# Attention probabilities scaled by their sums on GpSimd instead of VectorE

**Trace summary.** How to read it: one execution, slowest core, us unless ns; L and a number is a source line. 1 busy time by engine, 2 the same in 40 slices (tenths; PEclk the granted TensorE clock), 3 DMA queues, 4 the chain that set the end, 5 groups by cost and what they waited for, 6 DMA issues and landing times.

```text
span 1286.4 us, 14257 instructions; the slowest of 8 cores (1268.7 to 1286.4 us)
## 1 busy us (share of the span) xinstructions
PE 930.1 (72%) x4528; PEld 421.2 (33%) x4528; DVE 822.1 (64%) x740; ACT 346.4 (27%) x884; POOL 21.9 (2%) x44
## 2 busy tenths in 40 slices
PE   1969997987706666699999987975564747573655
PEld 0424443433303333344444433432121313231222
DVE  3536425688779999966666761356565756566564
ACT  2536644645405555533333230000000000000000
POOL 1111000000000000000000000000000000000000
PEclk9979998988959999999999997988687888687777
DMA  9999203899886888899999995499999999989895
GB/s 222 262 259 228 73 32 109 297 300 334 305 291 238 293 293 295 290 310 336 330 327 310 318 323 182 133 314 292 294 295 331 307 295 307 312 285 307 274 316 201
DMA packets 82329, 347.93 MB, mean 270 GB/s; under 512 B 9152, under 2 KB 9408, under 8 KB 63824
## 3 DMA queue, kind: packets, MB, share of 16 engines
q1 hardware_dynamic: 67280, 319.75, 74.0%
q0 software_dynamic: 5760, 10.49, 5.5%
q10 hardware_dynamic: 9216, 16.78, 4.4%
HBM read 349.08 MB, written 8.39 MB: 278 GB/s over the span
## 4 chain that ended last, share of the span: by engine, by line
DMA 36%; PE 28%; DVE 24%; issue 9%; ACT 2%; SPq 1%; DVEq 1%; ACTq 0%; PEldq 0%; POOLq 0%
DMA ring<-s 21%; PE ps L709 13%; DMA baseB<-s 9%; DVE baseA L279 8%; DVE baseA L263 5%; PE ps L634 5%; PE ps L725 4%; DVE baseB L263 4%; DMA kh<-x 3%; PE ps L747 2%; DVE small L361 2%; DMA cb_s<-cb 2%; ACT ps L461 1%; DMA baseA<-s 1%; PE ps L562 1%
## 5 line engine op out<-in xcount | busy, mean ns | idle before, releaser
L279 DVE SCALAR_TENSOR_TENSOR baseA<-ring,small,baseA 128x1024 f32<-128x1024 f32 x128 | 164.3, 1284 | 125.8 <-DMA ring<-s 120.6
L263 DVE SCALAR_TENSOR_TENSOR baseB<-ring,small,baseB 128x2048 f32<-128x2048 f32 x56 | 131.6, 2349 | 39.0 <-DMA ring<-s 37.6
L279 DVE SCALAR_TENSOR_TENSOR baseA<-baseB,small,baseA 128x1024 f32<-128x1024 f32 x96 | 123.3, 1285 | 41.9 <-DMA baseB<-s 36.1
L263 DVE SCALAR_TENSOR_TENSOR baseA<-ring,small,baseA 128x2048 f32<-128x2048 f32 x54 | 126.8, 2348 | 29.2 <-DMA ring<-s 28.1
L577 PE MATMUL ps<-wv_s,xn 128*128 128x512 bf16 (+1 forms) x304 | 73.7, 386 | 34.2 <-DVE kh L312 32.2
L505 ACT ACTIVATE wq_s<-ps,small 112x128 bf16<-112x128 f32 (+1 forms) x152 | 53.3, 362 | 88.2 <-DVE small L361 88.2
L709 PE MATMUL ps<-xn,gm 128*128 128x512 bf16 x320 | 72.1, 390 | 0.6 <-ACT qy L516 0.6
L738 PE MATMUL ps<-qy,wq_s 128*128 128x512 bf16 x256 | 59.5, 392 | 15.0 <-DMA wq_s<-wo 11.5
L747 PE MATMUL ps<-xn,ring 128*128 128x512 bf16 x160 | 43.0, 436 | 35.4 <-DVE ring L279 35.4
L658 PE MATMUL ps<-xn,wq_s 128*128 128x512 bf16 x256 | 66.9, 411 | 0.0
L634 PE MATMUL ps<-xn,qy 128*128 128x512 bf16 x256 | 63.7, 396 | 3.8 <-ACT ps L461 2.5
(11 more groups left out here) (121 smaller groups left out, 1276.9 us busy)
## 6 DMA issues: line engine op xcount, KB each, us to landing
ring<-s SPq DMA_DIRECT2D x126, 1024.0 KB, 7.0
ring<-s SPq DMA_DIRECT2D x128, 512.0 KB, 6.6
baseB<-s SPq DMA_DIRECT2D x128, 512.0 KB, 6.4
kh<-x SPq DMA_DIRECT2D x32, 512.0 KB, 8.8
baseA<-s SPq DMA_DIRECT2D x32, 512.0 KB, 7.1
baseA<-s SPq DMA_DIRECT2D x8, 1024.0 KB, 9.1
baseB<-s SPq DMA_DIRECT2D x8, 1024.0 KB, 9.6
wq_s<-xt ACTq DMA_DIRECT2D x32, 256.0 KB, 9.1
```

The lines of the kernel that those rows point to most:

```text
L263: v.scalar_tensor_tensor(dst, block1(n), s(S_G + e), base1[p % 2], op0=ALU.mult, op1=ALU.add).then_inc(S["v_merge"], 1)
L279: v.scalar_tensor_tensor(dst, ring2[n % 4], s(S_G + e), base2[g % 2], op0=ALU.mult, op1=ALU.add).then_inc(S["v_merge"], 1)
```

**Timings so far.**

- time, median of 3 runs: 1292.02 us (1289.35 to 1299.41)
- the profiled execution: 1288.07 us, span of the slowest core 1286.4 us
- TensorE busy: 930.1 us, 72% of the span
- VectorE busy: 822.1 us, 64%
- ScalarE busy: 346.4 us, 27%
- GpSimd busy: 21.9 us, 2%
- HBM read: 349.08 MB
- chain that ended last: DMA 36%, TensorE 28%, VectorE 24%, issue 9%

**Computes.**

```python
xn = layernorm(x)                                   # x: (4, 4096, 1024)
# attention, 8 heads of 128, window of 16 keys back
q, k = rms_norm(xn @ wq), rms_norm(xn @ wk); v = xn @ wv
scores = einsum('bhqd,bhkd->bhqk', q, k) / sqrt(128) + bias   # -1e9 outside the window
y = softmax(scores) @ v
attn = y @ wo
# feed-forward whose weights are mixed from 8 experts, per sequence
g = mean_over_tokens(relu(xn @ gate_w1.T + gate_b1) @ gate_w2.T + gate_b2)    # (4, 8)
mW1 = W1 + sum_e g[e] * TW1[e];  mW2 = W2 + sum_e g[e] * TW2[e]
ffn = gelu(xn @ mW1.T + mb1) @ mW2.T + mb2
out = x + attn + ffn
```

**Modification.** The product of the probabilities with the reciprocals of their sums goes from VectorE's program to GpSimd's, with the same operands and shapes. GpSimd waits for each unit's reciprocal (`v_rz`); TensorE's transposes wait for GpSimd (`g_prob`). VectorE's reciprocal gets a wait, from the fifth unit on, so that the four slots of reciprocals aren't overwritten before GpSimd has read them. The products stand in GpSimd's program behind the DMAs of the value weights and ahead of those of `wo`.

```diff
+        for i in range(NU):
+            nq = block_rows(i // 2)
+            nk = nq + HALO
+            rz = sm[0:nq, S_RZ + 4 * (i % 4): S_RZ + 4 * (i % 4) + 4]
+            pv = pr[i % 4].rearrange("p (h t) -> p h t", t=128)[0:nq, :, 0:nk]
+            q.wait_ge(S["v_rz"], i + 1)
+            q.tensor_tensor(pv, pv, rz.unsqueeze(2).to_broadcast([nq, 4, nk]),
+                            op=ALU.mult).then_inc(S["g_prob"], 1)
         for ht in range(8):
...
                 rz = sm[0:nq, S_RZ + 4 * (i % 4): S_RZ + 4 * (i % 4) + 4]
-                pv = pr[i % 4].rearrange("p (h t) -> p h t", t=128)[0:nq, :, 0:nk]
                 v.wait_ge(S["a_exp"], 4 * (i + 1))
+                if i >= 4:
+                    v.wait_ge(S["g_prob"], i - 3)
                 v.reciprocal(rz, z).then_inc(S["v_rz"], 1)
-                v.wait_ge(S["v_rz"], i + 1)
-                v.tensor_tensor(pv, pv, rz.unsqueeze(2).to_broadcast([nq, 4, nk]),
-                                op=ALU.mult).then_inc(S["v_prob"], 1)
...
-        t_.wait_ge(S["v_prob"], i + 1)
+        t_.wait_ge(S["g_prob"], i + 1)
```

More of the change, by code:

```diff
@@ L144, in build_program @@
              + ["v_st", "v_ag", "v_xn", "v_hb", "v_pr", "v_gr", "v_g", "v_mb", "v_merge", "v_kh", "v_khs",
-                "v_scale", "v_max", "v_rz", "v_prob", "v_ptc", "v_out",
+                "v_scale", "v_max", "v_rz", "g_prob", "v_ptc", "v_out",
                 "a_ln", "a_rs", "a_tr", "a_relu", "a_proj", "a_sq", "a_sqh", "a_lnh", "a_rbh", "a_ln1", "a_rb",
```

**Estimate beforehand.** VectorE was taken to bound attention; of 27 us from 38 shorter units, transfers allow at most 18, and likely exclusion with GpSimd leaves some 7. Predicted 1285 us, range 1269 to 1300.

**After the run.** Change in run time: -1.4%.

| | before | after |
|---|---|---|
| time, median (4 runs each) | 1293.92 us (1289.35 to 1299.41) | 1275.58 us (1274.70 to 1276.13) |
| the profiled execution, span of the slowest core | 1286.4 us | 1274.5 us |
| start of attention, mean of 8 cores | 377.4 us | 379.4 us |
| attention, mean | 159.6 us | 144.3 us |
| first product, mean | 236.9 us | 237.2 us |

The ratio is 0.9856, with a 95% interval of 0.9814 to 0.9897: the kernel became faster by 1.4%, 13 to 24 us. The stretches are read from each core's timeline: attention lasts from the first value matmul to the first matmul of the first product, and that product until the first matmul with `wo`. Attention became 15.3 us shorter; the two stretches behind it became 1.1 us longer together. So the time came out of attention alone, and nearly all of it reached the end.

The account below looks back on a forecast made before the run.

Parts of the forecast that it names:

- a change within 1%: Outcome for the whole kernel's time: neither faster nor slower by over 1%, given a chance of 0.48.
- That VectorE bounds attention, and that what is saved there reaches the end: Attention, about 386 to 540 us: VectorE busy 48.45 of 50 us; savings reach the end, as TensorE is full behind.
- A unit of 3.32 us if nothing else bound it: Attention: without scaling the copy follows the reciprocal 0.72 us earlier, unit 4.04 to 3.32 us, 38 units give 27 us.
- The transfers as the floor, about 3.57 us a unit and 18 us at most: Attention: each unit loads one expert block, so DMA keeps units above about 3.57 us; at most 18 us come back.
- Exclusion between GpSimd's product and the merge: Attention: both read two SBUF operands; if chained, unit 3.5 to 4.2 us, 18 us less to 6 more; likelier than not.
- The way to the slower side: Attention: GpSimd's product takes 2 us and delays the merge, unit 4.5 us, kernel near 1310 us; slower by over 1%: 0.14.

**Why the prediction was right in its direction and range, and too cautious in its size.**

The main cause: in attention VectorE was the bound, and one of its instructions left it for an engine that ran it in the shadow of others. Before, VectorE waited for 0.5 us in 120 us of attention. Taking the 0.69 us scaling off it shortened the undisturbed unit from 4.04 to 3.42 us, and attention from 159.6 to 144.3 us. Nearly the whole saving reached the end: the first product took 236.9 us before and 237.2 after, the second 503.0 and 503.8. The time fell from 1293.92 to 1275.58 us, by 18.3 us, where 7 were forecast. The range of 1269 to 1300 us held; the outcome given most chance, a change within 1%, did not come, and being faster by over 1% had been given 0.38.

- **That VectorE bounds attention, and that what is saved there reaches the end**: right. TensorE runs the first product without a gap, 60.00 of 60 us busy before and after, and simply starts earlier. In the chain of work that ended last, attention on the slowest core lasted from 383.05 to 542.23 us before (kernel before, start and length):

```profile
383.05 3.57 PE ps L577 x8
542.23 168.79 PE ps L709 x768
```

  and from 385.18 to 531.48 after (kernel after):

```profile
385.18 3.57 PE ps L584 x8
...
531.48 168.36 PE ps L716 x768
```

  There is a limit to it: with the blocks of this stretch loaded by half, attention fell by another 7.8 us, but the second product took 507.5 us, 3.7 more than after the change.

- **A unit of 3.32 us if nothing else bound it**: nearly right. With no product on any engine and half the bytes to load, a unit took 3.22 us. The copy then begins 0.08 us after the reciprocal does, where the sum had it wait for the 0.17 us of the reciprocal's record.

- **The transfers as the floor, about 3.57 us a unit and 18 us at most**: right in kind, a little generous in size, and this is what limits attention now. Attention gave back 15.3 us, and 14.2 with no product on any engine (on another chip), so about 15 and not 18 us was there: on the slowest core the DMA share averaged 0.91 from 390 to 530 us, where the sum took 0.95. With the blocks of this stretch loaded by half, VectorE's waits for the ring went and attention fell from 144.3 to 136.5 us (on another chip), so the transfers, with the lower clock behind their waits, keep 7.8 us of the gain. Without the product the same halving, on one chip, took attention from 145.4 to 129.1 us.

- **Exclusion between GpSimd's product and the merge, as a chain of reciprocal (0.17), handover (0.3), product and merge (2.34), for a unit of 3.5 to 4.2 us**: the mechanism is there, but the chain was too long, and so the forecast gain of some 7 us, from the middle of these bounds, was too small. With the measured product of 1.04 us the chain gives 3.85; the undisturbed unit took 3.42. The product begins 0.31 us after the reciprocal began, so reciprocal and handover, counted one after the other, overlap by 0.16. And the merge does not wait for the end of the product's record: it begins 0.39 us before that end and grows by only 0.18 (2.53 against 2.35). What is left of the product lies beside VectorE's copy and maximum, which take their operands from PSUM and kept their times (0.35 and 0.68 us beside the product, 0.36 and 0.68 without it). With half the bytes loaded, taking the product away altogether shortened the unit from 3.42 to 3.22 us and attention from 136.5 to 129.1: that 7.4 us is the price of the exclusion. With all bytes loaded, the kernel without any scaling took 145.4 us in attention (on another chip; its ratio to the kernel before was 0.9846, against 0.9856), no less than the 144.3 with the product on GpSimd: there the price is paid out of time in which the merge would wait for its block anyway.

- **The way to the slower side, a product of 2 us that holds the merge up**: doing the product twice tried it. Attention took 163.5 us, 3.8 more than with the scaling on VectorE. The two engines excluded each other, though mostly at GpSimd's cost: one product took 3.26 us beside a merge of 2.34, and 1.03 without one. So the change gains because GpSimd needs 1.04 us, about as long as VectorE spends on reciprocal, copy and maximum before the next merge (439.72 to 440.68, 0.96 us); with 2.1 us in its place the gain was gone.

The Trainium skill ("GPSIMD Engine Reference", section 3.1) gave by its 4497 ns for 2048 f32 an estimated 1.1 us for this product; the trace has 1.04 for 112x512 bf16. The Trainium skill ("SBUF — State Buffer", Who interferes with whom) says that an instruction of VectorE with two SBUF inputs and one of GpSimd that reads SBUF exclude each other, and that one with at most one SBUF input, outside VectorE's two-port modes, does not contend; the merge of 2.35 us that became 2.53 and 3.20, and the copy and maximum that kept their times, agree.

**What to carry to other kernels.**

Where VectorE bounds a stage, an operation can go to an idle engine even when that engine is slower (1.04 us against 0.69), if it runs beside instructions of VectorE that don't read two operands from SBUF and its result is needed only later (here the transposes come two steps behind). Before counting the gain, work out the next floor, here the transfers per unit: it took 7.8 of the 23 us by which attention fell with half the transfers. And count an exclusion at most by the part of the two instructions that really lies side by side (0.39 us here, which cost 0.18), not by the whole chain.

**What the hardware showed that was not expected.**

Of two instructions that exclude each other, the one whose record begins first need not win. The first product of the kernel after began 0.35 us before a merge and lost:

```profile
392.90 3.58 POOL L238 TENSOR_TENSOR wq_s<-wq_s,small 112x512 bf16<-112x512 bf16 x1 [280.83 <-DVE small L380]
```

The merge beside it kept its 2.34 us (kernel after, VectorE):

```profile
393.25 2.34 DVE L272 SCALAR_TENSOR_TENSOR baseA<-ring,small,baseA 128x2048 f32<-128x2048 f32 x1
```

In the steady state the product begins 0.65 us ahead (440.03 against 440.68), keeps its 1.04 us, and the merge grows. On every core of the kernel after, one of the first two products lost a lead of 0.34 to 0.36 us in this way. Products with a lead of 0.38 us or more kept their time; but later in attention so did seven with 0.32, so the lead alone doesn't decide, and what does was not found.

When the product wins, its lead sets the price. Two more pairs of the kernel after, with leads of 0.53 and 0.76 us:

```profile
422.36 1.04 POOL L238 TENSOR_TENSOR wq_s<-wq_s,small 112x512 bf16<-112x512 bf16 x1 [4.74 <-DVE small L380]
422.89 2.66 DVE L272 SCALAR_TENSOR_TENSOR baseB<-ring,small,baseB 128x2048 f32<-128x2048 f32 x1
...
429.78 1.04 POOL L238 TENSOR_TENSOR wq_s<-wq_s,small 112x512 bf16<-112x512 bf16 x1 [2.96 <-DVE small L380]
430.54 2.43 DVE L272 SCALAR_TENSOR_TENSOR baseB<-ring,small,baseB 128x2048 f32<-128x2048 f32 x1
```

Lead and growth over 2.35 us add up to 0.84 in both, and to 0.83 in the steady state (0.65 and 0.18), and on all cores merges that began 0.86 us or more behind a product took 2.35. So a merge is held until some 0.83 us after the product's record began, and not for the whole 1.04. A GpSimd record is rough in this profile, so these times hold for its records and not for the port itself.
